# Scattering the first layer's tokens to slots, multiplying out its shared expert ahead of the experts, and loading results ahead of shared weights, in a two-layer fused kernel on Trainium2

## The chip, the cores and the metric

The kernel runs on one core of one Trainium2 chip. The metric is device time in microseconds of one execution, over three runs; the host only lays arrays out. The core has a matrix engine (PE, with its weight loads PEld), a vector engine (DVE), a scalar engine (ACT), a general engine (POOL), and a queue engine (SP) that here only starts DMA transfers. Each engine runs its own list of instructions in order and waits on semaphores for the others. A transfer started by SP, ACT or POOL runs on 16 shared DMA engines.

## The reference

There are 1024 tokens (4 sequences of 256) of width 256. Two layers follow each other, each a mixer and a feed-forward part with experts, everything in float32:

```
x = x + cross_attention(norm(x), ctx)            # 16 heads
x = x + experts0(norm(x))                        # 64 experts, top 4, 64 rows each at most
x = x + state_space_mixer(ctx, norm(x))          # scan over 256 steps, gated by norm(x)
x = x + experts1(norm(x))                        # 32 experts, top 4
```

The first feed-forward part is the place of most of the change:

```
scores = softmax(flat @ Wr + bias); topk_scores, topk_idx = top_k(scores, 4)
pos = place of the pair (token, choice) in its expert's queue; valid = pos < 64
xb[eid, pos] = flat[tok]                          # 64 experts x 64 slots, zeros elsewhere
yb = (silu(xb @ Wg) * (xb @ Wu)) @ Wd             # by expert
out[tok] += yb[eid, pos] * (w * valid)            # four rows for each token
out += shared expert of every token: silu(flat @ Sg) * (flat @ Su) @ Sd
```

The second one has the same shape with 32 experts of hidden width 96, no limit of rows, and a gate on the shared expert.

## The kernel before, in words

Tokens lie as 8 tiles of 128 (`TILES`); there are 32 columns of pairs (`KT` = 4 choices x 8 tiles). The first layer's experts take `moe0.steps` = 16 steps of 256 slots (four experts each), the second layer's 24 steps. One step is: four transposes of the step's tokens `xb` on PE (`turn`), a copy `xbT` on ACT, gate and up products (`gate_up0`), silu on ACT, a product on DVE (`hT`), the down product (`down0`), and a copy to `yb` on DVE (`copy_y`). POOL then stores `yb` with two indirect DMAs, 128 rows each, to a row list `row_put` in `results_dram` (`store`, L636 to L643). `yb` has four buffers (`STORES`), so `copy_y` of a step waits for the stores of the step four before. Expert weights `ew` and tokens `xb` have eight buffers (`AHEAD`).

**Routing.** DVE finds the top 4 and from them one number a pair, `slot_i` (L1692). It then compares its parts with patterns (`place_hot`, `block_hot`), and PE multiplies these out (`rows_of_slots`, L952) to the list which row lies in which slot: `row_put` and `row_get` (L1748 to L1750). Both are ready after `rows_ready`.

**Layer 0.** The normed tokens are first stored to `tokens0_dram` (SP, L444). After POOL's three products of the shared expert (L624), it waits for `rows_ready` and gathers the tokens of every slot with two indirect DMAs a step (`load`, L629): eight steps ahead, then one step's loads and one step's stores in turn. PE multiplies the shared expert's hidden part while this starts (`shared`, L913), then runs the experts, and the shared expert's output product (`shared_out`, L934) comes behind them. DVE adds it (`shared_added`, L1758), and combines the results, four rows a token (L1868). SP waits for `sh_y_done`, loads the second layer's shared weights (L496), then the results (`result_loads`, L490), then the second layer's gate and up weights (L457).

**Layer 1.** Here POOL scatters: as soon as `slots_ready` it writes the tokens to their slots in `slots1_dram` with 32 indirect DMAs (L669). The shared expert is multiplied out in the meantime, PE issues warming products (`keep_warm`, with counts in `WARM`) and ACT loads the first eight steps' tokens with plain DMAs (L1348) when all scatters have landed (`scattered`, `late_scattered`); SP loads the others (L466). Down weights come in two halves, the first behind `slots_ready`, the second behind `rows_ready` (L478 to L481).

## Time and profile before

| | us |
|---|---|
| device time, median of 3 runs (lowest to highest) | 648.75 (647.94 to 654.19) |
| device time of the profiled execution | 651.34 |
| its span, first to last instruction | 649.6 |
| PE busy in the span | 552.6 |
| DVE busy | 393.8 |
| ACT busy | 355.4 |
| POOL busy | 327.8 |

The profiled execution is 2.6 us slower than the median, and 1.7 us of its time lie outside the span. Busy shares are averages over stages: attention and the scan fill the first 314 us, layer 0's feed-forward part the stretch to about 452 us, the gating of the mixer a short one, and layer 1's feed-forward part the rest. A view in order of time gives start, duration, engine, line and operation, and in brackets how long the engine stood idle ahead of it and what released it. Many operations are recorded through a helper, so that ACT's lines all read L1147; they are told apart by their tiles.

### The profile page before, as it was taken

The numbers are of one execution on the slowest core, as the hardware profiler recorded it, in microseconds if no ns is written. First come the engines' busy times: TensorE is split into PE (matmuls) and PEld (weight loads), VectorE is DVE, ScalarE is ACT, GpSimd is POOL, SyncE is SP. The second block draws the span as 40 slices with busy tenths as digits, with TensorE's granted clock in tenths as the row PEclk, the third lists the DMA queues.
The fourth block names the chain that finished last, engine by engine and source line by source line (L and its number), as shares of the span: only waits on it lengthen the run. The fifth ranks groups of instructions, "written<-read, shape, count | busy, mean of one in ns | idle before, by whom it ended". The sixth has DMA issues, their size and how long they took to land.

```text
span 649.6 us, 10374 instructions
## 1 busy us (share of the span) xinstructions
PE 552.6 (85%) x3352; PEld 413.8 (64%) x3352; DVE 393.8 (61%) x1090; ACT 355.4 (55%) x846; POOL 327.8 (50%) x256
## 2 busy tenths in 40 slices
PE   6999998999999999997997977815999969999800
PEld 4965776787777777765553855715954856777500
DVE  3843245788788879999833742329756614745533
ACT  4856688998999988997314322004322205566402
POOL 1220002577787778885237677704017732666613
PEclk9999899999999999997979998966789978999955
DMA  8876900023223113220473782289306266442172
GB/s 281 280 278 260 330 0 1 2 92 104 66 68 126 65 65 131 66 66 0 162 317 96 240 325 77 72 272 367 109 27 176 97 186 199 150 146 85 44 228 95
DMA packets 53245, 93.34 MB, mean 144 GB/s; under 512 B 5552, under 2 KB 41800, under 8 KB 52944
## 3 DMA queue, kind: packets, MB, share of 16 engines
q1 hardware_dynamic: 44112, 75.05, 34.2%
q0 software_dynamic: 6912, 15.61, 7.2%
q10 hardware_dynamic: 2176, 2.10, 1.1%
q8 instruction: 25, 0.41, 0.3%
q14 instruction: 20, 0.16, 0.1%
HBM read 68.62 MB, written 27.39 MB: 148 GB/s over the span
## 4 chain that ended last, share of the span: by engine, by line


## 5 line engine op out<-in xcount | busy, mean ns | idle before, releaser
L639 POOL DMA_INDIRECT results_dram<-yb,row_put x80 | 80.7, 1009 | 55.9 <-issue 37.0
L598 POOL TENSOR_TENSOR y_ssm<-y_ssm,weighted 128x1024 f32<-128x1024 f32 x32 | 75.7, 2367 | 43.9 <-DVE weighted L1520 43.5
L1514 DVE TENSOR_TENSOR_SCAN bank<-bank,drive 128x512 f32<-128x512 f32 x64 | 78.5, 1227 | 1.9 <-POOL drive L579 0.2
L579 POOL TENSOR_TENSOR drive<-du_sb,b_bc 128x1024 f32<-128x1024 f32 x32 | 75.6, 2365 | 2.3 <-DMA c_bc<-bc_dram 2.1
L1147 ACT ACTIVATE sh_up<-bank 128x192 f32<-128x192 f32 (+2 forms) x56 | 21.9, 391 | 88.7 <-PE bank L929 54.2
L1147 ACT ACTIVATE probs<-probs,negmax 128x256 f32<-128x256 f32 x128 | 63.3, 501 | 7.9 <-DVE negmax L1493 7.8
L807 PE MATMUL bank<-vo_w,attT 128*128 128x256 f32 x256 | 62.5, 388 | 1.2 <-ACT attT L1147 0.7
L855 PE MATMUL bank<-probsT,ctxN_cur 128*128 128x512 f32 x128 | 60.9, 598 | 1.3 <-ACT probsT L1147 1.3
L799 PE MATMUL bank<-ctxT,qT 128*128 128x256 f32 (+1 forms) x256 | 62.0, 386 | 0.0
L793 PEld LDWEIGHTS bank<-xnT,qk_w 128*128 128x128 f32 x256 | 48.7, 190 | 18.9 <-issue 13.9
L793 PE MATMUL bank<-xnT,qk_w 128*128 128x256 f32 (+1 forms) x256 | 60.5, 379 | 0.0
L929 PE MATMUL bank<-xnT,shared_w 128*128 128x512 f32 x128 | 60.2, 630 | 0.0
L1147 ACT ACTIVATE xbT<-bank 128x512 f32<-128x512 f32 x40 | 23.8, 597 | 60.6 <-PE bank L973 60.4
L799 PEld LDWEIGHTS bank<-ctxT,qT 128*128 128x128 f32 x256 | 49.1, 193 | 9.4 <-ACT qT L1147 2.3
L1147 ACT ACTIVATE probs<-probs,rowinv 128x256 f32<-128x256 f32 x128 | 54.3, 499 | 0.4 <-DVE rowinv L1501 0.4
L1493 DVE CUSTOM_DVE_ANT_0 probs<-bank,mask_cur 128x256 f32<-128x256 f32 x128 | 46.5, 420 | 10.9 <-issue 10.9
L807 PEld LDWEIGHTS bank<-vo_w,attT 128*128 128x128 f32 x256 | 47.2, 195 | 7.6 <-ACT attT L1147 1.5
L1147 ACT ACTIVATE probsT<-bank 128x512 f32<-128x512 f32 x64 | 34.7, 594 | 29.0 <-PE bank L842 28.7
L711 PE MATMUL bank<-ident 128*128 128x128 f32 x192 | 29.4, 327 | 20.5 <-DMA xb<-results_dram 18.3
L1520 DVE TENSOR_TENSOR weighted<-bank,c_bc 128x512 f32<-128x512 f32 x64 | 44.3, 692 | 3.0
L929 PEld LDWEIGHTS bank<-xnT,shared_w 128*128 128x128 f32 x128 | 25.7, 204 | 30.7 <-issue 30.7
L1824 DVE COPY yb<-bank 128x512 f32<-128x512 f32 x40 | 27.5, 687 | 26.9 <-DMA results_dram<-yb,row_put 22.9
(198 smaller groups left out, 1133.8 us busy)
## 6 DMA issues: line engine op xcount, KB each, us to landing
ew<-in_experts_w SPq DMA_DIRECT2D x16, 768.0 KB, 8.6
b_bc<-bc_dram SPq DMA_DIRECT2D x16, 512.0 KB, 3.6
c_bc<-bc_dram SPq DMA_DIRECT2D x16, 512.0 KB, 4.7
slots_dram<-zeros SPq DMA_DIRECT2D x3, 2048.0 KB, 16.2
ew<-in_experts_gu SPq DMA_DIRECT2D x1, 6144.0 KB, 25.5
fold_w<-in_fold_w SPq DMA_DIRECT2D x8, 640.0 KB, 6.4
results_dram<-zeros SPq DMA_DIRECT2D x2, 2048.0 KB, 15.5
xb<-results_dram SPq DMA_DIRECT2D x8, 512.0 KB, 8.7
```

Of the source, the lines that this page charges most:

```text
L579: nc.gpsimd.tensor_tensor(drive[:, c, :], du_sb[:, c, :], b_bc[:, BC_BUF[j], :], ALU.mult).then_inc(drive_set, 1)
L598: nc.gpsimd.tensor_tensor(y_ssm[:, c, :], y_ssm[:, c, :], weighted[:, c, :], ALU.add).then_inc(y_added, 1)
L639: nc.gpsimd.indirect_dma_start(out=moe.results, out_offset=bass.IndirectOffsetOnAxis(ap=row_put[:, 2 * s + u:2 * s + u + 1], axis=0), in_= ...
L793: ins = mm(bank[into][:, j * SEQ:(j + 1) * SEQ], qk_w[:, hp, j, c, :], xnT[:, c, bass.ds(b * SEQ, SEQ)], start=(c == 0), stop=(c == DC - 1))
L799: ins = mm(bank[1 + j // 2][:, j % 2 * SEQ:(j % 2 + 1) * SEQ], qT[:, hp % 2, j * P:(j + 1) * P], ctxT[:, bass.ds(b * SEQ, SEQ)], start=Tru ...
L807: ins = mm(bank[6][:, a * D:(a + 1) * D], attT[:, hp % 2, (2 * j + a) * P:(2 * j + a + 1) * P], vo_w[:, hp, j, :], start=(hp == 0 and j == ...
L855: ins = mm(bank[TURNED_BANK][:], ctxN_cur[:, s, :], probsT[:, hp % 2, s, :], start=(s == 0), stop=(s == 1))
L929: ins = mm(bank[first + h][:], shared_w[:, w * 1024 + c * SHARED + j * P: w * 1024 + c * SHARED + (j + 1) * P], xnT[:, c, h * 512:(h + 1) ...
L1147: return nc.scalar.activation(out_, in_, func, **kw)
L1493: ins = v.tensor_tensor_reduce(out=probs[:, hp % 2, j, :], in0=bank[1 + j // 2][:, j % 2 * SEQ:(j % 2 + 1) * SEQ], in1=mask_cur[:, 0:SEQ], ...
L1514: v.tensor_tensor_scan(bank[STATE_BANK][:], bank[DECAY_BANK[h]][:], drive[:, c, r], 0.0, ALU.mult, ALU.add).then_inc(scan_done, 1)
L1520: v.tensor_tensor(weighted[:, c, r], bank[STATE_BANK][:], c_bc[:, BC_BUF[j], r], ALU.mult).then_inc(product_set, 1)
```

## The change

Layer 0 now works as layer 1 did. POOL scatters the tokens to `slots_dram`, one array for both layers, which is zeroed once; ACT loads the first eight steps, SP the other eight, each ahead of that step's weights. Six small DVE operations turn `slot_i` into the true slot, and the old number is kept as `code_i`. `shared_out` of layer 0 stands ahead of the experts, with 12 warming products behind it. SP loads the results ahead of the second layer's shared weights. The patterns for the comparison are two small ones, made at the start instead of at 30 us, and the compared arrays have another layout and place in memory (in `yb` and `xb`); thus both halves of the down weights of layer 1 can be loaded as soon as layer 0 is combined. `LATE_SCATTERS` is 4 instead of 8, and the warming ahead of layer 1's tokens 24 products instead of 22.

```diff
-WARM = {... "layer 1's tokens": 22}
-LATE_SCATTERS = 8
+WARM = {... "layer 0's tokens": 12, "layer 1's tokens": 24}
+LATE_SCATTERS = 4
...
+            def tokens(moe, s, k):
+                sp.wait_ge(moe.xt_done, s - (AHEAD - 1))
+                sp.dma_start(xb[:, k], dst_tokens(moe.tokens[bass.ds(s * STEP, STEP), :])
+                             ).then_inc(moe.tokens_loaded[k], 16)
...
-                sp.wait_ge(ln_out, TILES * 2)
-                sp.dma_start(dst_tokens(moe0.tokens), xn[:]).then_inc(moe0.tokens_stored, 16)
...
+                        tokens(moe0, s, k)
                         sp.wait_ge(moe0.y_done, s - (AHEAD - 1))
                         weights(s, k)
...
-                sp.wait_ge(moe1.slots_ready, 1)
+                sp.wait_ge(moe0.combined, DVE_TILES)
                 load(0)
-                sp.wait_ge(moe1.rows_ready, 1)
                 load(1)
...
+                result_loads(moe0)
                 sp.wait_ge(moe0.sh_y_done, 4)
                 sp.dma_start(shared_w[:], t["shared1_w"]).then_inc(ld_shared1, 16)
-                result_loads(moe0)
...
-                    for s in range(AHEAD, moe.steps):
-                        pool.wait_ge(moe.xt_done, s - AHEAD + 1)
-                        load(s)
-                        store(s - AHEAD)
...
+                pool.wait_ge(moe.slots_ready, 1)
                 if moe is moe0:
+                    pool.wait_ge(moe.slots_ready, 2)
+                pool.wait_ge(slots_zeroed, 16 * (ROWS1 // 2048))
+                for k in range(TOPK):
+                    for a in range(TILES):
+                        c = k * TILES + a
+                        nc.gpsimd.indirect_dma_start(
+                            out=moe.tokens, out_offset=bass.IndirectOffsetOnAxis(ap=slot_i[:, c:c + 1], axis=0),
+                            in_=xn[:, a, :], in_offset=None, bounds_check=moe.blocks * P - 1, oob_is_err=False,
+                        ).then_inc(moe.scattered if moe is moe0 or c < KT - LATE_SCATTERS else late_scattered, 16)
+                pool.wait_ge(moe.rows_ready, 1)
...
-                if moe is moe1:
-                    shared_out(moe)
+                shared_out(moe)
+                if moe is moe0:
+                    pe.wait_ge(moe.scattered, 16 * KT)
+                    pe.wait_ge(moe.sh_y_added, 4)
+                    pe.wait_ge(moe.rows_ready, 1)
+                    keep_warm(bank[7], WARM["layer 0's tokens"])
+                else:
...
                 experts(moe)
-                if moe is moe0:
-                    shared_out(moe)
...
+                else:
+                    act.wait_ge(moe.scattered, 16 * KT)
+                act.wait_ge(moe.rows_ready, 1)
+                for k in range(AHEAD):
+                    load_tokens(k, k)
...
+                code = slot_i
+                if moe is moe0:
+                    code = code_i
+                    steps.mark(v.tensor_copy(code[:], slot_i[:]))
+                    steps.mark(v.tensor_scalar(part_i[:, 0, :], slot_i[:], 1, E0 * CAP - CAP, ALU.logical_shift_right,
+                                               ALU.bitwise_and))
+                    steps.mark(v.tensor_scalar(part_i[:, 1, :], slot_i[:], KEY_STRIDE - 1, None, ALU.bitwise_and))
+                    steps.mark(v.tensor_scalar(part_i[:, 2, :], slot_i[:], CAP, DROPPED_SHIFT, ALU.bitwise_and,
+                                               ALU.logical_shift_left))
+                    steps.settle()
+                    steps.wait(v.tensor_tensor(part_i[:, 1, :], part_i[:, 1, :], part_i[:, 2, :], ALU.add))
+                    v.tensor_tensor(slot_i[:], part_i[:, 0, :], part_i[:, 1, :], ALU.add).then_inc(moe.slots_ready, 1)
...
-                v.tensor_tensor(place_hot[:], iota_pk[:], part_f[:, 1, :].unsqueeze(1).broadcast_to([P, P, KT]),
-                                ALU.is_equal).then_inc(moe.places_ready, 1)
+                v.tensor_tensor(place_hot, place_pattern[:].unsqueeze(1).broadcast_to([P, KT // 2, P, 2]),
+                                halves[:, 1].unsqueeze(2).broadcast_to([P, KT // 2, P, 2]), ALU.is_equal
+                                ).then_inc(moe.places_ready, 1)
...
+                shared_added()
                 if moe is moe1:
-                    shared_added()
                     rows()
...
-                if moe is moe0:
-                    shared_added()
-                    dve.wait_ge(moe.sh_y_added, 4)
```

On POOL, before, layer 0 from its shared products: `L631` gathers a step's tokens, `L639` stores results, 128 rows an instruction.

```order
L624 TENSOR_TENSOR hshT<-sh_silu,sh_up 128x512 x3
L631 DMA xb<-tokens_dram,row_get 128x256 x18
L639 DMA results_dram<-yb,row_put 4096x256 x2
L631 DMA xb<-tokens_dram,row_get 128x256 x2
L639 DMA results_dram<-yb,row_put 4096x256 x2
```

The same place on POOL in the change, where `L643` is the scatter and `L627` the store.

```order
L619 TENSOR_TENSOR hshT<-sh_silu,sh_up 128x512 x3
L643 DMA slots_dram<-xn,slot_i 6144x256 x32
L627 DMA results_dram<-yb,row_put 4096x256 x32
L658 TENSOR_TENSOR xr<-xr,xb 128x256 x8
L619 TENSOR_TENSOR hshT<-sh_silu,sh_up 128x512
```

Sixty-four indirect DMAs stay sixty-four, but all 32 of the first kind now stand ahead of the first store.

On PE, before, from the products that make the row list in layer 0 (`L958`) to the first steps of the experts.

```order
L958 MATMUL bank<-block_rows,place_hot 128x64 x32
L929 MATMUL bank<-xnT,shared_w 128x512 x16
L973 MATMUL bank<-ident,xb 128x128 x8
L990 MATMUL bank<-xbT,ew 64x64 x16
L973 MATMUL bank<-ident,xb 128x128 x4
```

The same place in the change.

```order
L931 MATMUL bank<-xb,yb 128x64 x32
L905 MATMUL bank<-xnT,shared_w 128x512 x16
L920 MATMUL bank<-shared_w,hshT 128x256 x32
L687 MATMUL bank<-ident 128x128 x12
L945 MATMUL bank<-ident,xb 128x128 x8
```

The shared expert's output (`L920`) and 12 warming products (`L687`) have come between the shared products and the first transposes.

On SP, before, from the layer's token store to the second layer's weights.

```order
L444 DMA tokens_dram<-xn 128x8x256
L439 DMA ew<-in_experts_w 128x1536 x8
L447 UNCONDITIONAL_BRANCH
L439 DMA ew<-in_experts_w 128x1536 x8
L447 REGISTER_ALU
L447 COMPARE_AND_BRANCH
L496 DMA shared_w<-in_shared_w 128x3072
L490 DMA head<-results_dram 128x4x256 x4
L490 DMA xb<-results_dram 128x4x256 x4
L457 DMA ew<-in_experts_gu 128x32x384
```

On SP in the change, the end of the loop over the last eight steps and what follows.

```order
L436 DMA xb<-slots_dram 128x2x256
L442 DMA ew<-in_experts_w 128x1536
L448 REGISTER_ALU
L448 COMPARE_AND_BRANCH
L488 DMA head<-results_dram 128x4x256 x4
L488 DMA xb<-results_dram 128x4x256 x4
L495 DMA shared_w<-in_shared_w 128x3072
L459 DMA ew<-in_experts_gu 128x32x384
```

Token loads stand between the weights of the last eight steps, and the shared weights stand behind the eight result loads.

## Rows read from the trace of the kernel before

**Rows 1.** In order of time, POOL, layer 0: start, duration, operation, [idle, releaser].

```profile
327.35 1.39 POOL L624 TENSOR_TENSOR hshT<-sh_silu,sh_up 128x512 f32<-128x512 f32 x1 [1.89 <-ACT sh_silu L1147]
335.57 1.23 POOL L631 DMA_INDIRECT xb<-tokens_dram,row_get  x1 [6.83 <-DVE row_get L1750]
...
362.60 1.02 POOL L639 DMA_INDIRECT results_dram<-yb,row_put  x1 [3.04 <-DVE yb L1824]
...
402.34 0.99 POOL L639 DMA_INDIRECT results_dram<-yb,row_put  x1 [0.30 <-issue]
...
421.68 0.99 POOL L639 DMA_INDIRECT results_dram<-yb,row_put  x1 [0.30 <-issue]
```

**Rows 2.** In order of time, from layer 0's last products to its combining.

```profile
411.09 13.98 PE L947 MATMUL bank<-shared_w,hshT 128*128 128x256 f32 x64
...
425.10 0.33 SPq L496 DMA_DIRECT2D shared_w<-in_shared_w  x1
...
434.34 3.63 DVE L1868 SCALAR_TENSOR_TENSOR xr<-head,wts,xr 128x256 f32<-128x256 f32 x8 [8.55 <-DMA head<-results_dram]
```

**Rows 3.** In order of time, layer 1, POOL: the first and the last of 32 scatters.

```profile
485.03 1.01 POOL L669 DMA_INDIRECT slots_dram<-xn,slot_i  x1 [3.38 <-DVE slot_i L1692]
...
526.91 0.98 POOL L669 DMA_INDIRECT slots_dram<-xn,slot_i  x1 [0.30 <-issue]
```

**Rows 4.** In order of time, layer 1, from token loads to the first store.

```profile
533.01 4.08 ACTq L1348 DMA_DIRECT2D xb<-slots_dram  x8
535.96 1.94 PE L973 MATMUL bank<-ident,xb 128*128 128x128 f32 x8 [6.44 <-DMA xb<-slots_dram]
...
537.26 1.27 ACT L1147 ACTIVATE xbT<-bank 128x512 f32<-128x512 f32 x2 [29.66 <-PE bank L973]
...
547.34 0.98 POOL L639 DMA_INDIRECT results_dram<-yb,row_put  x1 [19.45 <-issue]
```

**Rows 5.** By tile `slots_dram`, layer 1: all its transfers together.

```profile
DMA to landing us min/median/max: 2.4/2.8/8.4
```

**Rows 6.** DMA issues of 520 to 545 us: count, size of one, median to landing.

```profile
down_w<-in_experts_d SPq DMA_DIRECT2D x1, 1536.0 KB, 9.5
...
slots_dram<-xn,slot_i POOLq DMA_INDIRECT x7, 6.0
```

**Rows 7.** In order of time, layer 0's steps: first copies, then DVE alone.

```profile
354.95 1.07 ACT L1147 ACTIVATE xbT<-bank 128x512 f32<-128x512 f32 x2
...
361.09 0.69 DVE L1824 COPY yb<-bank 128x512 f32<-128x512 f32 x1 [0.16 <-PE bank L1004]
363.67 0.69 DVE L1824 COPY yb<-bank 128x512 f32<-128x512 f32 x1 [0.16 <-PE bank L1004]
...
376.90 0.69 DVE L1824 COPY yb<-bank 128x512 f32<-128x512 f32 x1 [3.07 <-DMA results_dram<-yb,row_put]
```

**Rows 8.** In order of time, POOL: second store of step 1.

```profile
369.23 1.00 POOL L639 DMA_INDIRECT results_dram<-yb,row_put  x1 [0.31 <-PE bank L973]
```

**Rows 9.** In order of time, end of layer 1.

```profile
619.11 0.98 POOL L639 DMA_INDIRECT results_dram<-yb,row_put  x1 [0.30 <-issue]
...
626.55 3.63 DVE L1868 SCALAR_TENSOR_TENSOR xr<-hshT,wts,xr 128x256 f32<-128x256 f32 x8 [10.72 <-DMA hshT<-results_dram]
```

**Rows 10.** By windows, PE in warming: window, length, busy (count), granted clock, DMA share, GB/s.

```profile
445.00:446.00 1.00, 1.00 (x7) 0.50 1.06 375
```

**Rows 11.** By windows, all engines, while layer 0's last eight weights load.

```profile
372.00:376.00 4.00, 4.00 (x75) 3.49 (x70) 1.58 (x11) 1.59 (x4) 3.08 (x4) 1.00 1.01 396
```

**Rows 12.** In order of time, DVE, making the row list, layer 0 then layer 1.

```profile
323.12 0.18 DVE L1724 TENSOR_SCALAR part_i<-slot_i 128x32 int32<-128x32 int32 x1
...
324.26 3.35 DVE L1737 TENSOR_TENSOR place_hot<-iota_pk,part_f 128x4096 bf16<-128x4096 bf16 x1
...
506.51 2.29 DVE L1737 TENSOR_TENSOR place_hot<-iota_pk,part_f 128x4096 bf16<-128x4096 bf16 x1
```

**Rows 13.** In order of time, PE, layer 0: shared products after the row list.

```profile
333.73 16.59 PE L929 MATMUL bank<-xnT,shared_w 128*128 128x512 f32 x32
```

More of the change, by code:

```diff
@@ L92 @@
 WARM = {"first loads": 6, "last sequence's norm": 10, "mixer's norm": 30, "layer 1's norm": 28,
-        "layer 1's tokens": 22}
-LATE_SCATTERS = 8
+        "layer 0's tokens": 12, "layer 1's tokens": 24}
+LATE_SCATTERS = 4
 TABLE_BANK = 0
@@ L627, in expert_tokens @@
             def expert_tokens(moe):
-                def load(s):
-                    for u in range(2):
-                        nc.gpsimd.indirect_dma_start(
-                            out=xb[:, s % AHEAD, u, :], out_offset=None, in_=moe.tokens,
-                            in_offset=bass.IndirectOffsetOnAxis(ap=row_get[:, 2 * s + u:2 * s + u + 1], axis=0),
-                            bounds_check=TOKENS - 1, oob_is_err=False).then_inc(moe.tokens_loaded[s % AHEAD], 16)
                 def store(s):
@@ L677, in combine @@
+                pool.wait_ge(moe.rows_ready, 1)
+                if moe is moe0:
+                    pool.wait_ge(zero_filled, 16 * (TOPK * TOKENS // 2048))
+                for s in range(moe.steps):
+                    store(s)
             def combine(moe):
@@ L942, in shared_out @@
                         pe.wait_ge(moe.sh_silu_done, 2 * SC)
-                    if a == TILES // 2 and moe is moe0:
-                        pe.wait_ge(moe.y_copied, moe.steps)
                     for j in range(SC):
```

120 lines of the change are left out of this document (45 added, 75 removed).

## The prediction

> **What bounds the kernel now.** I first read the page for the stages, then the views in order of time for the two feed-forward parts, engine by engine, since a wait there has an end. Up to the routing of layer 0 nothing on a waited path changes, so the sum begins there.
>
> In layer 0 the path is POOL's. It stands idle for 6.83 us until the row list is there, issues its first gather at 335.57, and from then on one indirect DMA about every 1.3 us; the first store goes at 362.60, the last at 421.68 [rows 1]. The 15 spacings from 402.34 to 421.68 make 1.289 us each, and the 64 DMAs take 87 us with one wait, of 3.04 us. PE, ACT and DVE can make a step in 2.58 us (copies at 361.09 and 363.67 [rows 7]), which is just what two stores cost POOL, 2 x 1.289. The output product of the shared expert takes PE 13.98 us beside the stores and holds no engine up but SP: it ends with SP's shared weights load at 425.10, and the results queue behind that. DVE combines from 434.34 [rows 2], 12.66 us behind the last store's issue. In layer 1, where nothing is ahead of the results, the same way takes 626.55 - 619.11 = 7.44 us [rows 9].
>
> In layer 1 the 32 scatters take 526.91 - 485.03 = 41.88 us from first to last issue, 31 spacings of 1.351 [rows 3]. The last is issued at 526.91, but ACT starts its loads at 533.01, 6.10 us later [rows 4]. Over the layer a transfer to or from the slots lands in 2.8 us; the seven scatters of 520 to 545 us take 6.0, beside the second half of the down weights, which lands in 9.5 [rows 5, 6].
>
> **The change, part by part.** I follow layer 0's new chain in the times of the trace before.
>
> *Start of the scatters.* They need the slots, not the row list. The six added DVE operations cost under 0.2 each by the row of `part_i`, some 1.2 us with their waits, so the slots are ready at about 324.4; POOL's third product ends at 327.35 + 1.39 = 328.74 and hides that [rows 1, 12]. First scatter: 328.74 + 0.30 (its gap before an issue) = 329.04, 6.5 us ahead of the first gather. The place comparison moves 1.2 us later, onto the third product, and here its time is 3.35 against 2.29 in layer 1 [rows 12]. If the product had to wait for its end (324.26 + 1.2 + 3.35 = 328.8) and ran its 1.39 then, the scatters would start 1.4 us later; I take 0, since the products met it before and kept to 1.39. By the Trainium skill, page "SBUF — State Buffer", section "Who interferes with whom", a DVE operation with two SBUF inputs excludes a POOL operation that reads SBUF for the whole instruction; that speaks for the later start, the sum would be 1.4 us higher by it, and no row here shows a full block of this pair.
>
> *The scatters.* The last is issued 31 spacings on. By layer 1: 329.04 + 41.88 = 370.92. The lower bound is the spacing of plain stores, 31 x 1.289 = 40.0, 1.9 us less. I take layer 1's, the same instruction.
>
> *Landing and loads.* Layer 0 has no big load in flight then; its first eight weights are long in. I take 3.0 us (the 2.8 and some to start), with layer 1's 6.10 as the upper and the least landing, 2.4, as the lower bound [rows 4, 5]. ACT loads from 373.9. PE's 12 warming products are 24 rows of the trace; at 7 a microsecond at the clock level 0.50 (1.2 GHz) [rows 10] they take 3.4 to 3.7 us, to 377.6; the first tokens are there 535.96 - 533.01 = 2.95 us after ACT's first load, at 376.9, and so hidden. From turn to copy layer 1 takes 537.26 - 535.96 = 1.30 [rows 4]: `xbT` at 378.9. From there to the first store layer 0 took 362.60 - 354.95 = 7.65 before [rows 1, 7]: 386.55, where before it was 362.60.
>
> *The stores.* Thirty-two without a gather between: the last is issued at 386.55 + 31 x 1.289 = 426.5, against 421.68: **+4.8 us**. This holds only while no store waits for a buffer. The cover for it is thin: a buffer's cycle is landing + copy 0.69 + POOL's pick-up 0.82 (362.60 - 361.78) + the two issues 2.33, and the four steps it may take are 10.3 us, so a landing may last 6.5 us. With weights loading (DMA share 1.01, 396 GB/s [rows 11]), step 1's second store, which ends at 370.23 [rows 8], freed its buffer at 376.90 [rows 7]: 6.7 us. I add 0.5 us for this. The bounds are 0 and, at a landing of 10 us for two and a half cycles, 2.5 x 3.5 = 8.8. By the Trainium skill, page "DMA: Bandwidth & Descriptors", section "Queues, rings and completion order", an engine serves its queue rows in turn, a packet each; by that, more bytes queued on SP do not make a store land later, and the sum keeps 0.5, where a landing that grew with SP's queue would give up to 8.8. The trace agrees so far: 6.7 us, with several weight loads queued.
>
> *Weights and tokens.* The eight late weights and now SP's eight token loads, 1 MB a step, wait for steps that run at 2.58 us. With the stores that is 8 x 1.3 MB = 10.5 MB, at 396 GB/s 27 us from about 384, so 411; the last step needs its own at about 420. Hidden by 9 us. The removed token store (1 MB) lay beside the shared products and costs nothing either way.
>
> *Shared output.* PE ends the shared products at 333.73 + 16.59 = 350.3 [rows 13], up to 1.5 later for the later row list, and 14 us of output product end at 366, 8 us ahead of the scatters' landing at 373.9. Hidden by that wait; without it, it would cost its 14 us. At the old place it was hidden too, beside the stores.
>
> *Results ahead of shared weights.* 7.44 instead of 12.66: **-5.2 us**. The shared weights are needed for layer 1's products some 45 us later.
>
> Layer 0 in sum: +4.8 + 0.5 - 5.2 = **+0.1 us**. Five microseconds of drain and start-up eat what the load order gives.
>
> *Layer 1.* Both halves of the down weights now load behind layer 0's combining, while no one waits for DMA, and are in when the scatters start or shortly after. The last scatter lands as undisturbed: 6.10 - 3.0 = **-3.1 us**. Its bounds are 0 and 6.10 - 2.4 = 3.7. The 24 warming products wait for 28 scatters and end just ahead of the tokens. The new patterns and their layout, the one operation less behind the row list and the shorter POOL start (the old patterns were written at 30 us, with POOL idle before and behind) lie on no waited path: 0.
>
> Sum: +0.1 - 3.1 = -3.0 us on the profiled execution's 651.34, so 648.3; the profiled one is 2.6 us above the median of the runs, and against the median 648.75 I get **645.8 us**.
>
> **The rivals.** *A, stores wait for buffers.* Speaks for it: 6.7 us against 6.5 allowed. Against: it was 6.7 only once DMA was full, and POOL issued its indirect DMAs as densely before. At landings of 8 to 10 us layer 0 grows by 2.5 x 1.5 = 3.8 to 8.8: 649 to 654.5.
>
> *B, slower by layer 1's start-up.* From last scatter to first store layer 1 takes 547.34 - 526.91 = 20.43 us [rows 3, 4]; I take 386.55 - 370.92 = 15.63. If the landing of scatters is slow by itself, not by the load beside it, layer 0 pays 3.1 more and layer 1 gains nothing: 645.8 + 6.2 = 652.0, slower than before. It decides from a first store 1.6 us or more later than mine together with an equal loss in layer 1. Against it: the 2.8 us.
>
> *C, the down load is not what layer 1 waits for*, but something else puts the same wait there, so the change does not do what it can: layer 1 gains 0, the sum is 648.9.
>
> *D, more is won.* Spacings of 1.289 in layer 0 and 1 (-1.9 each), landings of 2.4 (-0.6 each): 645.8 - 5.0 = 640.8. For it: most spacings are 1.29, the long ones are few. Against: layer 1 showed them with the same instruction.
>
> **How the numbers follow.** Chances: my forecast, within 643 to 648.5, 0.50; A 0.16; B 0.12; C 0.10; D 0.12. The range 641 to 652.5 leaves out the upper third of A, a few of B's and the lowest of D's, and what I have not seen, together 2 in 10. Changes of under 1% (6.5 us) cannot be told from none here. Faster by over 1%, below 642.3: most of D, 0.11. Slower, above 655.2: A's worst and B with late scatters, 0.08. Within 1%: 0.81.
>
> **What would show it.** First scatter 6 to 7 us before the old first gather; 41 to 42 us to the last; first store 15 to 16 us after it; stores 1.29 apart with no wait of `yb` copies for stores beyond 0.5 us in all; 7.4 us from last store to combining; in layer 1, ACT's loads about 3 us after the last scatter. The forecast is wrong if copies of `yb` wait for stores by microseconds, if ACT's loads still start 6 us behind, or if steps wait for weights.

## The result, and the profile after

| | before | after |
|---|---|---|
| device time, median (lowest to highest), 11 runs each, us | 649.82 (646.86 to 654.19) | 643.93 (639.13 to 646.21) |
| device time of the profiled execution | 651.34 | 643.61 |
| its span | 649.6 | 641.9 |

The ratio is 0.9899, with an interval of 0.9863 to 0.9936: 6 us less, just at the edge of the 1% that the prediction takes as the least difference, and the interval reaches to both sides of it. Forecast were 3.0 us less and 645.8 us. The time lies in the forecast's range, but twice as much was won as the sum had.

All times in the next rows come from the kernel after. First POOL and DVE while the routing ends, in order of time (start, duration, engine, line, operation, idle time ahead and its releaser). The rows of before are [rows 1, 12].

```profile
319.82 1.27 POOL L619 TENSOR_TENSOR hshT<-sh_silu,sh_up 128x512 f32<-128x512 f32 x1 [4.09 <-ACT sh_silu L1118]
...
326.79 2.23 POOL L619 TENSOR_TENSOR hshT<-sh_silu,sh_up 128x512 f32<-128x512 f32 x1 [2.17 <-ACT sh_silu L1118]
329.20 1.43 POOL L643 DMA_INDIRECT slots_dram<-xn,slot_i  x1 [0.18 <-issue]
...
370.16 0.97 POOL L643 DMA_INDIRECT slots_dram<-xn,slot_i  x1 [0.30 <-issue]
383.66 0.97 POOL L627 DMA_INDIRECT results_dram<-yb,row_put  x1 [12.53 <-DVE yb L1814]
...
423.48 0.97 POOL L627 DMA_INDIRECT results_dram<-yb,row_put  x1 [0.30 <-issue]
```

```profile
323.48 1.17 DVE L1712 TENSOR_SCALAR part_i<-code_i 128x32 int32<-128x32 int32 x1
324.57 0.17 DVE L1713 TENSOR_SCALAR part_i<-code_i 128x32 int32<-128x32 int32 x1
...
325.61 2.29 DVE L1726 TENSOR_TENSOR yb<-place_pattern,part_f 128x4096 bf16<-128x4096 bf16 x1
```

The slots are there at 323.45, but POOL's third product ends at 329.02, so the scatters begin behind it, as forecast (329.04 against 329.20). The product took 2.23 us where the two ahead of it took 1.27 and 1.26, and it ends 1.1 us behind the place comparison (the third line), which ends at 327.90. A product that stands still until then and runs its 1.1 to 1.26 us behind it fits these times. The other way round, DVE's first integer operation took 1.17 us beside POOL's second product (323.36 to 324.62) and the same kind 0.17 behind it.

Now PE and ACT between the scatters' landing and the first steps, in order of time.

```profile
330.12 1.11 PE L931 MATMUL bank<-xb,yb 128*128 128x64 bf16 x32 [1.09 <-DVE xb L1734]
331.06 13.98 PE L905 MATMUL bank<-xnT,shared_w 128*128 128x512 f32 x32
344.88 13.98 PE L920 MATMUL bank<-shared_w,hshT 128*128 128x256 f32 x64
372.39 4.57 PE L687 MATMUL bank<-ident 128*128 128x128 f32 x24 [13.54 <-DMA slots_dram<-xn,slot_i]
376.80 1.04 PE L945 MATMUL bank<-ident,xb 128*128 128x128 f32 x8
```

```profile
372.37 4.08 ACTq L1319 DMA_DIRECT2D xb<-slots_dram  x8
377.44 1.08 ACT L1118 ACTIVATE xbT<-bank 128x512 f32<-128x512 f32 x2 [27.67 <-PE bank L945]
```

The shared expert's output lies in a gap, as forecast: PE is through at 358.9 and then waits 13.54 us for scatters. ACT's loads start 2.21 us behind the last scatter. The granted clock by windows (window, length, busy time of PE, PEld, DVE, ACT, POOL with counts, clock, DMA share, GB/s):

```profile
374.00:378.00 4.00, 3.84 (x27) 3.60 (x25) 0.00 (x0) 0.56 (x2) 0.00 (x0) 0.77 0.91 289
378.00:382.00 4.00, 3.82 (x73) 3.39 (x74) 2.05 (x12) 1.68 (x5) 0.00 (x0) 1.00 0.87 288
```

The stores, by the tile `yb`, over layer 0's steps: who waited for a copy into it, and how long a store took to land.

```profile
who waited for it (us, times):
  POOL results_dram L627: 12.8, 2
...
DMA to landing us min/median/max: 2.3/4.4/6.9
```

In the same view the copies wait for PE alone (14 of 16), never for a store. The end of layer 0, in order of time, against [rows 2], and layer 1 against [rows 3, 4, 9]:

```profile
425.78 2.03 SPq L488 DMA_DIRECT2D head<-results_dram  x4
...
433.94 1.37 SPq L495 DMA_DIRECT2D shared_w<-in_shared_w  x1
```

```profile
430.89 3.63 DVE L1854 SCALAR_TENSOR_TENSOR xr<-head,wts,xr 128x256 f32<-128x256 f32 x8 [11.36 <-DMA head<-results_dram]
```

```profile
482.87 1.01 POOL L643 DMA_INDIRECT slots_dram<-xn,slot_i  x1 [3.34 <-DVE slot_i L1666]
...
524.54 0.97 POOL L643 DMA_INDIRECT slots_dram<-xn,slot_i  x1 [0.30 <-issue]
539.42 0.97 POOL L627 DMA_INDIRECT results_dram<-yb,row_put  x1 [13.91 <-DVE yb L1814]
```

```profile
527.01 4.03 ACTq L1319 DMA_DIRECT2D xb<-slots_dram  x8
531.22 1.08 ACT L1118 ACTIVATE xbT<-bank 128x512 f32<-128x512 f32 x2 [25.73 <-PE bank L945]
```

Where the 7.7 us between the two spans lie. Layer 0 is counted from the last output of the first phase, POOL's last `y_ssm`: it starts at 313.93 before and at 313.39 after (0.5 us less, in a stretch where only the making of the patterns and places in memory changed). From there to the combining before took 434.34 - 313.93 = 120.41 us and after 117.50: **-2.9**. From the combining to the first scatter of layer 1 it is 50.69 and 51.98: **+1.3**, which the change did not make (below). From first to last scatter 41.88 and 41.67, from last scatter to first store 20.43 and 14.88: **-5.6**. The stores take 71.77 and 72.33, from there to the combining it is 7.44 and 6.95; both together leave +0.1. Sum: -0.5 - 2.9 + 1.3 - 0.2 - 5.6 + 0.1 = -7.8, the difference of the spans within 0.1.

### The profile page after: what moved, and what is told of

The parts are those of the page before. It is cut to its first block, busy times and chain, and to the rows that moved or that the text cites. A ratio compares the mean times of both kernels' runs of the same rounds, so it can differ in the third digit from the quotient of the medians.

```text
span 641.9 us, 10445 instructions
## 1 busy us (share of the span) xinstructions
PE 543.3 (85%) x3380; PEld 406.8 (63%) x3380; DVE 392.9 (61%) x1094; ACT 355.4 (55%) x846; POOL 321.9 (50%) x255
## 4 chain that ended last, share of the span: by engine, by line
## 5 line engine op out<-in xcount | busy, mean ns | idle before, releaser
L627 POOL DMA_INDIRECT results_dram<-yb,row_put x80 | 79.4, 993 | 61.1 <-DVE yb L1814 43.0
L593 POOL TENSOR_TENSOR y_ssm<-y_ssm,weighted 128x1024 f32<-128x1024 f32 x32 | 75.4, 2359 | 42.8 <-DVE weighted L1494 42.5
L643 POOL DMA_INDIRECT slots_dram<-xn,slot_i x64 | 65.7, 1026 | 22.4 <-issue 19.1
L687 PE MATMUL bank<-ident 128*128 128x128 f32 x220 | 34.6, 332 | 44.0 <-DMA xb<-results_dram 22.5
L687 PEld LDWEIGHTS bank<-ident 128*128 128x128 f32 x220 | 33.7, 246 | 44.9 <-issue 22.9
L905 PE MATMUL bank<-xnT,shared_w 128*128 128x512 f32 x128 | 58.9, 619 | 0.0
```

The lines of the kernel that those rows point to most:

```text
L593: nc.gpsimd.tensor_tensor(y_ssm[:, c, :], y_ssm[:, c, :], weighted[:, c, :], ALU.add).then_inc(y_added, 1)
L627: nc.gpsimd.indirect_dma_start(out=moe.results, out_offset=bass.IndirectOffsetOnAxis(ap=row_put[:, 2 * s + u:2 * s + u + 1], axis=0), in_= ...
L643: nc.gpsimd.indirect_dma_start(out=moe.tokens, out_offset=bass.IndirectOffsetOnAxis(ap=slot_i[:, c:c + 1], axis=0), in_=xn[:, a, :], in_of ...
L687: mm(free_bank[:, 0:P], ident[:], ident[:], start=True, stop=True)
L905: ins = mm(bank[first + h][:], shared_w[:, w * 1024 + c * SHARED + j * P: w * 1024 + c * SHARED + (j + 1) * P], xnT[:, c, h * 512:(h + 1) ...
```

## The experiments

Each was timed in five rounds with the kernel before on the same chip, in three groups. That kernel's median was 649.10 us beside the first repeat, results behind, results first and late down weights; 650.07, on another chip, beside the early output, no warming, the old stride and the first of the two runs on POOL's products; and 650.25 beside the other four. Between groups only the ratios can be compared. L0 below is the time from the first phase's last output to layer 0's combining in the profiled execution: 120.4 us in the kernel before, 117.5 in the changed one. It is steadier than the whole, since the first phase alone varies by 5 us between profiled executions.

### The changed kernel again

> The changed kernel once more, beside the others on the same chip. Both theories: about 6 us under the kernel before, with the last scatter to ACT's first load in 2.2 to 2.5 us in both layers, and first copy of tokens to first store 6.2 us in layer 0 and 8.2 us in layer 1.

> The changed kernel once more, as the measure for the three others on the same chip. 0.9896 of the kernel before, as in the first repeat, within 0.004; the combining of layer 0 begins 117.5 us behind the last output of the first phase (117.44 and 117.50 in its two profiles so far).

Measured: 642.03 us, ratio 0.9896 (0.9851 to 0.9942), and 643.28 us, 0.9888 (0.9845 to 0.9931). The gain is 1% each time. L0 was 117.4 and 118.8. The two views of PE's clock in the middle, behind the gating of the mixer, first of the profiled execution after, then of the last repeat, show why a single profile has 2 to 4 us of play:

```profile
468.00:472.00 4.00, 4.00 (x11) 2.45 (x11) 2.46 (x17) 0.00 (x0) 0.00 (x0) 0.50 1.11 208
```

```profile
468.00:472.00 4.00, 4.00 (x35) 3.76 (x34) 0.42 (x2) 0.89 (x3) 0.00 (x0) 1.00 1.11 214
```

Both have PE busy all through, but at 0.50 (1.2 GHz) a group of eight shared products takes 6.48 us and at 1.00 (2.4 GHz) 3.68 us, and from combining to first scatter it is 51.98 us in the one and 48.18 in the other. The +1.3 above is of this kind. The last repeat also shows that layer 1's first step has play of its own: from first copy to first store it took 9.51 us there, against 8.20 and 8.17 in the two other profiles of this kernel.

### Results behind the shared weights again

```diff
-                result_loads(moe0)
                 sp.wait_ge(moe0.sh_y_done, 4)
                 sp.dma_start(shared_w[:], t["shared1_w"]).then_inc(ld_shared1, 16)
+                result_loads(moe0)
```

> The changed kernel with the shared weights of layer 1 loaded ahead of the results again. My prediction's term: 5.2 us slower, as in the kernel before. Rival: with the shared output already multiplied out ahead of the experts, what SP waits for is long done, so the load is issued at about 400 us, behind the last weights, and is over before the results: 0 us; then it was the early shared output, not the order, that took the load from the way of the results.

Measured: 642.81 us, 0.9883 (0.9833 to 0.9933); no difference to the repeat. SP, in order of time:

```profile
401.66 0.33 SPq L494 DMA_DIRECT2D shared_w<-in_shared_w  x1
426.79 2.03 SPq L488 DMA_DIRECT2D head<-results_dram  x4
```

The shared weights are issued at 401.66, right behind the last experts' weights: with the output product done by 359 their wait is long over, and they lie out of the results' way in either order. From last store (424.47) to combining (431.92) it is 7.45 us. So in this kernel the order of the loads does nothing, against the prediction's 5.2 us; the early output has already given them.

### The kernel before, results first and nothing else

```diff
+                result_loads(moe0)
                 sp.wait_ge(moe0.sh_y_done, 4)
                 sp.dma_start(shared_w[:], t["shared1_w"]).then_inc(ld_shared1, 16)
-                result_loads(moe0)
```

> The kernel before with only the two SP steps swapped: results ahead of layer 1's shared weights. Theory: last store to combining 7.4 instead of 12.7 us, so 5 us faster than the kernel before. Rival, the wait moves on (shared weights late for layer 1's products or results held up otherwise): less than 2 us.

Measured: 644.44 us, 0.9913 (0.9880 to 0.9947). L0 is 115.4, which is 5.0 less than before, and last store to combining 427.98 - 420.43 = 7.55. One moved line gives 5 us where the output is late. Its layer 0 is 2.1 us *shorter* than that of the changed kernel, the first sign that the scatter costs something.

### The changed kernel with the output behind the experts

```diff
-                shared_out(moe)
+                if moe is moe1:
+                    shared_out(moe)
...
                 experts(moe)
+                if moe is moe0:
+                    shared_out(moe)
```

DVE's additions move with it, and the banks of PSUM are as before.

> The changed kernel with layer 0's shared output behind the experts again, results still ahead of the shared weights. If the order of the loads alone frees the results, as the prediction had it, nothing changes but the clock: PE stands idle from 345 to 372 us and starts its first steps at the lower clock or after a wait, 0 to 1 us. Rival: its 14 us of products run beside the last steps, where scatters have left the steps one store behind another, and the output is ready some 3 us behind the last store, still ahead of the results: 0. Second rival: the four additions on DVE come when the results are there, and the combining starts 3 us later.

Measured: 643.31 us, 0.9898 (0.9866 to 0.9931), as much as the changed kernel beside it. In the profile it is not quite nothing. The first and the last of DVE's four additions, and the combining:

```profile
424.46 0.69 DVE L1761 TENSOR_TENSOR xr<-xr,bank 128x512 f32<-128x512 f32 x1 [2.76 <-PE bank L922]
...
434.82 0.69 DVE L1761 TENSOR_TENSOR xr<-xr,bank 128x512 f32<-128x512 f32 x1 [2.77 <-PE bank L922]
435.54 3.63 DVE L1862 SCALAR_TENSOR_TENSOR xr<-head,wts,xr 128x256 f32<-128x256 f32 x8
```

PE's output products run from 420.81 to 434.79, behind its last step, and the combining waits for the fourth addition: it begins 9.86 us behind the last store (425.68) instead of 7.41, the second rival's way, 2.4 us where it had 3. PE's clock stays at 1.00 from 420 to 438, where it falls to 0.50 in the changed kernel; whether that gives the 2.4 us back is open, and the medians can't tell it. With the results first, then, moving the output ahead is worth 2.4 us in the profile and nothing that the times show (0.9898 against 0.9888).

### The kernel before, output ahead of the experts

The same move as in the change, but with gathers:

```diff
+                shared_out(moe)
+                if moe is moe0:
+                    pe.wait_ge(moe.sh_y_added, 4)
                 ...
                 experts(moe)
-                if moe is moe0:
-                    shared_out(moe)
```

> The kernel before with only layer 0's shared output product moved ahead of the experts. Theory: with gathers, the experts could start beside them at 350 us, and 14 us of product ahead of them put the first store and all later ones off by about 12 us, while the shared weights are out of the way of the results (5.2 us won): about 7 us slower than the kernel before. Rival, POOL is the bound anyway and hides the product: 5 us faster.

Measured: 654.05 us, 1.0081 (1.0046 to 1.0116): the only version that is slower than before. The first store comes 7.9 us later than in the kernel above with results first (369.21 against 361.30, with the first phase's ends 0.2 us apart), where 12 were expected. PE's 13.98 us come ahead of steps whose tokens are there, but 4.5 us of them lie where PE had waited anyway, and the first step behind them takes 6.16 us instead of 7.65. From last store to combining it is 7.35 us. So the kernel is 4 to 5 us slower than the kernel before, where 7 were expected. Behind a scatter the same products are free, as the prediction had it.

### All of the change but the scatter

This is the kernel before with its gathers and its late output, and with everything else: results first, patterns and their layout, memory, down weights behind the combining, 4 late scatters and 24 warming products in layer 1.

> The kernel before with all of the change but the scatter: layer 0's tokens go to one tensor and are gathered by row as before, and its shared output stays behind the experts; results go ahead of the shared weights, the patterns, their layout and the memory are new, the down weights load behind the combining. My theory: the scatter cost layer 0 about 2 us (117.5 us to the combining against 115.4 where only the results were moved ahead) and layer 1's gain comes from the memory, so this kernel is 2 us faster than the changed one, about 640.5 where that has 642.5; combining 115 to 116 us behind the first phase's last output, ACT's loads 2.5 us behind layer 1's last scatter. Rival: the gathers, which pay for a later first transfer, want the row list earlier than the new layout gives it, and the two are equal within 1 us. Second rival: the scatter is worth its place, and this kernel is 2 us slower.

Measured: **634.89 us, 0.9771 (0.9731 to 0.9811)**, 8.4 us faster than the changed kernel beside it (643.28) and the fastest of all: four times the gain that I expected of it over the changed kernel. L0 is 110.8, 6.7 to 8.0 less than the changed kernel's. With results first and the old patterns it was 115.4; so the new patterns and layout give 4.6 us here. PE in order of time, first with the old layout (the kernel with results first), then with the new one:

```profile
328.50 4.12 PE L958 MATMUL bank<-block_rows,place_hot 128*128 128x64 bf16 x32 [0.25 <-DVE block_rows L1743]
332.44 16.59 PE L929 MATMUL bank<-xnT,shared_w 128*128 128x512 f32 x32
```

```profile
326.72 1.11 PE L953 MATMUL bank<-xb,yb 128*128 128x64 bf16 x32 [0.25 <-DVE xb L1742]
327.67 13.98 PE L924 MATMUL bank<-xnT,shared_w 128*128 128x512 f32 x32
```

Two terms show: the row products take 1.11 us instead of 4.12, and the 32 shared products behind them 13.98 instead of 16.59, because the clock does not fall. The windows of the two kernels, old layout first:

```profile
330.00:335.00 5.00, 5.00 (x25) 3.52 (x24) 0.66 (x4) 0.00 (x0) 0.72 (x1) 0.59 0.96 397
335.00:340.00 5.00, 5.00 (x10) 2.18 (x9) 0.12 (x1) 1.08 (x2) 3.78 (x5) 0.72 0.29 86
```

```profile
330.00:335.00 5.00, 5.00 (x13) 2.17 (x12) 0.69 (x1) 1.27 (x3) 4.09 (x4) 1.00 0.81 310
```

Together 5.6 us. The place comparison is no part of it: it took 3.36 us in both kernels. With gathers both terms are on the path: ACT's last silu of these products and its table loads stand ahead of the first `xbT`, which comes 35.45 instead of 41.06 us behind the last output. One microsecond is lost again in the first step, which now begins with the clock at 0.50 and takes 8.69 us instead of 7.65:

```profile
346.00:350.00 4.00, 3.00 (x38) 2.59 (x38) 1.65 (x7) 1.61 (x5) 3.08 (x4) 0.50 0.35 104
```

With scatters the two terms end in PE's gap of 13.5 us and give nothing. The rest of the way from 0.9913 to 0.9771 is layer 1: its last scatter to first store takes 15.2 us instead of 20.5. Of these 5.3 us, 3.7 are ACT's earlier loads (2.49 us behind the last scatter instead of 6.23) and 1.6 the first step (8.40 instead of 9.99).

The price of the scatter stands in the same two profiles, this one's numbers against the changed kernel's, from the first phase's last output: to the first indirect DMA 19.03 against 15.81 us; from there to the first store 25.11 (329.85 to 354.96) against 54.46 (329.20 to 383.66); from first to last store 59.13, with gathers between them, against 39.82; to the combining 7.52 against 7.41. Sums: 110.8 and 117.5. The scatter starts earlier and frees the stores of the gathers, but no step can begin before all 32 have landed, and from the last scatter to the first store 13.50 us pass, in which POOL issues nothing. In the kernel with gathers POOL has one wait of 0.98 us between its first gather and its last store, besides the 0.3 us before each issue. The output's place isn't the cause: with it behind the experts the scatter kernel took 643.31 us.

### Down weights as late as before

```diff
-                sp.wait_ge(moe0.combined, DVE_TILES)
+                sp.wait_ge(moe1.slots_ready, 1)
                 load(0)
+                sp.wait_ge(moe1.rows_ready, 1)
                 load(1)
```

> The changed kernel with the two loads of layer 1's down weights back behind the slots and behind the row list. Theory: the second load, beside the last scatters, makes them land late (about 6 us from last issue to ACT's first load instead of 2.5), and the idle PE then begins the experts at the clock's low level (first copy to first store 10 us instead of 8.2): 3.6 + 1.9 = 5.5 us slower than the changed kernel. Rival, the place of the load is of no matter: 0 us. Rival, only the landing counts: 3.6 us.

Measured: 647.15 us, 0.9981 (0.9951 to 1.0010), 5.1 us slower than the repeat: nearly the whole gain of the changed kernel is gone. The way is not quite the one of before. ACT and PE, layer 1, in order of time:

```profile
525.68 4.02 ACTq L1320 DMA_DIRECT2D xb<-slots_dram  x8
531.81 0.60 ACT L1119 ACTIVATE xbT<-bank 128x512 f32<-128x512 f32 x1 [30.12 <-PE bank L946]
```

```profile
523.24 8.02 PE L688 MATMUL bank<-ident 128*128 128x128 f32 x48 [10.96 <-DMA slots_dram<-xn,slot_i]
```

ACT's loads start 4.94 us behind the last scatter (520.74) instead of 2.47; about 6 were expected. The warming products wait for 28 scatters that land late too, so they end at 531.3, and the first `xbT` comes 6.13 us behind the loads instead of 4.21. The second term of the expectation did not come: the first step took 8.17 us, not 10. So the profile has 2.5 us of landing and 1.9 of late warming, 4.4 in all. The landing shows beside it: the median of layer 1's last scatters is 6.0 us before [rows 6]. In the DMA issues of 505 to 535 us it is this in the changed kernel, then with late down weights:

```profile
slots_dram<-xn,slot_i POOLq DMA_INDIRECT x16, 2.4
```

```profile
slots_dram<-xn,slot_i POOLq DMA_INDIRECT x14, 4.8
```

Rival C, that the down load is not what layer 1 waits for, is refuted. But putting it back brings only 2.5 of the 3.6 us by which the kernel before was later; `LATE_SCATTERS`, which stayed at 4, was not tried by itself.

### No warming products

```diff
-        "layer 0's tokens": 12, "layer 1's tokens": 24}
+        "layer 0's tokens": 0, "layer 1's tokens": 0}
```

> The changed kernel without the warming products ahead of the tokens of either layer. Theory: the first steps run at the clock's low level, so first copy to first store takes about 7.6 us instead of 6.2 in layer 0 and 10 instead of 8.2 in layer 1, while in layer 0 the copy itself comes up to 0.8 us sooner: 2.5 us slower than the changed kernel in all. Rival, the clock is of no matter there, since POOL sets the pace: 0 us.

Measured: 645.61 us, 0.9922 (0.9891 to 0.9954). That is 0.3% above the ratio of the changed kernel, which the intervals can't tell from none; 2.5 us were expected. The profile has both sides of it in layer 0: without them the first `xbT` comes 4.12 us behind ACT's loads instead of 5.07, but the first step then takes 7.66 us instead of 6.22, in a window at the low clock (no warming products):

```profile
378.00:382.00 4.00, 4.00 (x67) 3.55 (x68) 1.48 (x10) 1.47 (x3) 0.00 (x0) 0.58 1.04 349
```

From loads to first store it is 11.78 us without and 11.29, 11.38 and 12.58 with them. In layer 0 they bring nothing certain. In layer 1 the first store comes 12.85 us behind the loads without, and 12.41, 12.37 and 13.71 with them in the three profiles of the changed kernel; the first step took 8.65 us, not the 10 that were expected. There, too, nothing certain is shown.

### The old stride of the place pattern

```diff
-        place_hot = ....rearrange("p (c t q) -> p c t q", t=P, q=2)
+        place_hot = ....rearrange("p (t c q) -> p c t q", t=P, q=2)
```

> The changed kernel with the compared array laid out in memory with a stride of 64 bytes between the 128 places that one weight load reads, as in the kernel before, instead of 4. My prediction: 32 row products take about 4.1 us again in layer 0 instead of 1.1, and this is hidden: 0 us. Rival, the quick row list is part of what was won more than forecast: 2 to 4 us slower than the changed kernel.

Measured: 646.30 us, 0.9939 (0.9910 to 0.9967). The row products take 2.20 us, not the 4.1 that were expected and that the full old layout takes. Most of these 2.20 us ran at the granted clock 0.50, where the new layout takes 1.86 (in the first run of the next experiment), so this row alone does not separate stride and clock. Layer 1's products do: at 1.00 in both kernels they take 2.19 us with the old stride against 1.55. The comparison takes 3.62 us instead of 2.29 in layer 0:

```profile
326.88 3.62 DVE L1726 TENSOR_TENSOR yb<-place_pattern,part_f 128x4096 bf16<-128x4096 bf16 x1
...
332.61 2.20 PE L931 MATMUL bank<-xb,yb 128*128 128x64 bf16 x32 [2.32 <-DVE xb L1734]
```

POOL's third product waits for that comparison too, and the first scatter comes 17.03 us behind the first phase's last output instead of 15.81. L0 is 118.4. Of the some 3 us by which the ratio is worse, the profile shows 0.9 in layer 0 and 1.2 in layer 1's scatters; neither is beyond the spread of single profiles, and the intervals overlap.

### Two of POOL's three products on DVE

```diff
-EARLY_H = 3, 1
+EARLY_H = 1, 1
...
+                if moe is moe0:
+                    shared_h(moe.early_h, moe.early_h + 2)
```

The added lines stand behind the writing of the slots.

> The changed kernel with POOL making one product of layer 0's shared hidden part instead of three; DVE makes the other two, behind the slots. Theory: the scatters then wait for the slots alone, not for the third product, so they start some 4.5 us sooner (about 324.7 in the times of the changed kernel's first profile instead of 329.2), and all of layer 0 with them: 4.5 us faster than the changed kernel. Rival: DVE's later row list holds PE back in the shared products by so much that the output product ends behind the scatters: less than 1 us is won, or something is lost.

> The changed kernel with one of POOL's three products of the routing left to it and two on DVE behind the slots, once more beside the changed kernel itself. If the first run was no accident (0.9856 against 0.9896 of the kernel before), it is 2 to 3 us faster than the changed kernel: scatters begin 11.1 us behind the last output instead of 15.8, their spacing is 1.37 instead of 1.32. Rival: within 0.5 us of it, the first result being the chip's scatter.

Measured: 639.91 us, 0.9856 (0.9815 to 0.9897), and 640.55 us, 0.9845 (0.9800 to 0.9890), which is 2.7 us faster than the changed kernel beside it. The intervals overlap in each pair, but both runs agree, and layer 0 is shorter in both profiles: L0 is 114.1 and 115.2. The first expectation had 4.5 us. POOL, in order of time (the second run):

```profile
325.25 1.18 POOL L643 DMA_INDIRECT slots_dram<-xn,slot_i  x1 [3.39 <-issue]
...
329.37 3.03 POOL L643 DMA_INDIRECT slots_dram<-xn,slot_i  x1 [0.30 <-issue]
```

The scatters begin 11.1 us behind the last output instead of 15.8. The fourth takes 3.03 us, beside the place comparison of 329.26 to 331.54, so a scatter's issue is held up as a product is; from first to last scatter it is 42.5 and 42.9 us instead of 41.0, and 1.6 to 1.9 us of the 4.7 go back so. With scatters the third product on POOL was the bound, as the prediction had it.

This kernel also has the new layout's row products behind a longer wait of PE. PE, in order of time (the second run):

```profile
332.79 1.11 PE L931 MATMUL bank<-xb,yb 128*128 128x64 bf16 x32 [2.99 <-DVE xb L1736]
333.74 15.67 PE L905 MATMUL bank<-xnT,shared_w 128*128 128x512 f32 x32
```

## Why the prediction was right or wrong

**First scatter.** 329.04 forecast, 329.20 measured; counted from the last output, 0.7 us late. The step that failed is "the products met it before and kept to 1.39". In the kernel before the third product began only 0.26 us ahead of the comparison's end (327.35 against 327.61) [rows 1, 12], so it hardly met it. The one that did was the second, which began 0.34 us ahead of the comparison (324.26) and ended at 325.47:

```profile
323.92 1.55 POOL L624 TENSOR_TENSOR hshT<-sh_silu,sh_up 128x512 f32<-128x512 f32 x1 [2.29 <-ACT sh_silu L1147]
```

The comparison beside it took 3.35 us instead of 2.29: the block stood in the rows of before, with POOL ahead and DVE held up. The sum read it as the comparison's own length. The rule of the Trainium skill, page "SBUF — State Buffer", section "Who interferes with whom", was set aside for this reading. By it the two exclude each other for a whole instruction, and the trace of the changed kernel agrees: POOL's third product took 2.23 us against 1.26 and ended 1.1 us behind the comparison. It cost 0.7 and not 1.4 us, since the comparison, now behind the second product, took 2.29 us, not 3.35, and so ended 0.4 us before the time that the sum had for it, and the product needed 1.1 us behind it, not 1.39.

**Scatters.** 41.88 us forecast, 40.96 measured (31 x 1.321): mis-sized by 0.9, towards rival D. Layer 1's own spacing stayed at 41.67, so its longer time was not the late down load.

**Landing.** 3.0 us forecast, 2.21 measured: mis-sized by 0.8; layer 1 has 2.47. The lower bound, 2.4, was nearer.

**Warming and turning.** 5.0 us forecast from ACT's loads to `xbT` and 5.07 measured, which is luck: the warming products took 4.57 us, not 3.4 to 3.7, and from turn to copy it was 0.64 us (376.80 to 377.44), not 1.30. The term also has play: 4.12 without warming products, 6.36 in the last repeat.

**The first step.** "From there to the first store layer 0 took 7.65 before" was the largest miss of layer 0: it took 6.22. PE had waited before that step, and the clock was low in it; the kernel before, PE in order of time, then by windows:

```profile
355.68 1.62 PE L990 MATMUL bank<-xbT,ew 128*64 128x64 f32 x32 [4.48 <-ACT xbT L1147]
```

```profile
354.00:358.00 4.00, 2.32 (x36) 2.18 (x36) 1.95 (x8) 2.29 (x5) 3.08 (x4) 0.77 0.38 100
```

With warming products in that place it is 1.00. Two kernels show this step by itself: with the output products just ahead of it the kernel before took 6.16 us, and without warming products the changed one took 7.66. In layer 1 the step took 10.08 us before and 8.20 after, so in this pair of profiles a third of layer 1's gain was not forecast. There the cause is less sure: the same changed kernel took 9.51 in the last repeat, and 8.65 without warming products.

**Stores.** 31 x 1.289 forecast, 39.82 us or 31 x 1.285 measured. The 0.5 us for buffers that are not free was 0: the median landing was 4.4 us, the longest 6.9, with 6.5 allowed. Rival A did not come. By the Trainium skill, page "DMA: Bandwidth & Descriptors", section "Queues, rings and completion order", an engine takes its queue rows in turn, packet by packet; the trace agrees so far that the longest landing was no longer with eight steps' tokens and weights queued on SP (6.9 us) than with the weights alone (7.3 in the kernel with results first, 6.6 in the one without the scatter). The median did grow, from 2.8 and 2.4 in those two to 4.4.

**Results.** 7.44 us forecast, 7.41 measured, for the wrong reason. The step "results ahead of shared weights: -5.2" names the order, and the runs showed that the early output alone does it too: 7.45 us with it and the old order. The new order alone gives 7.55 in the kernel with gathers, but 9.86 with scatters, where the late additions then hold up the combining. So once the output is early, the order adds nothing.

**Shared output.** Forecast to end at 366, 8 us ahead of the scatters' landing; it ended at 358.9, 13.5 us ahead of it. Hidden, as forecast, and with more to spare, since the row products took 1.11 us and the shared products 13.98 instead of 16.59.

**Layer 0 in sum.** +0.1 forecast, -2.9 measured: +0.7 - 0.9 - 0.8 + 0.1 - 1.4 - 0.5 = -2.8 from the terms above, and stores and results make up -0.2. Four of the five misses went the same way. The first step was taken from a place of before where the clock was low; the landing and the spacing were taken near their upper values.

**Layer 1.** -3.1 forecast for the landing, -3.6 measured (6.10 to 2.47). The bound of 3.7 held. That the late down weights are a cause is shown by putting them back, which costs 2.5 us of landing; the other 1.1 no run shows by itself. The first step's 1.9 us came on top in this pair of profiles.

**Patterns and layout.** 0 forecast; "on no waited path" is right for a kernel with scatters, apart from the comparison, whose end holds up POOL's third product (0.7 us here, 1.2 more with the old stride). But this part gives 4.6 us if the scatter is left out.

**The rivals.** B (slower by layer 1's start-up) is out: in both layers ACT loads within 2.5 us of the last scatter. D (more is won) is what partly happened; the sum of its terms is 5.0, of which 2.4 came (0.9 and 0.2 by spacings, 0.8 and 0.5 by landings); the rest was in none of its terms, and the largest part of it is the first step of both layers.

What the edits are worth, as far as the runs show it: results out of the shared weights' way 5 to 6 us; earlier down weights about 5; the patterns and layout 4.6 with gathers, next to nothing with scatters. Together that is the 15 us by which the kernel with gathers beats the one before. The scatter with its early output **loses 8.4 us** of them: by the profiles 4.6 that the layout could not give and 2.1 on top of that in layer 0. The other 1.7 no profile assigns; it is within what the first phase and the middle vary by. The prediction did not ask this: it priced each part against the kernel before, and the scatter's +4.8 us stood in it beside gains that do not need the scatter.

## What to carry to other kernels

A change of several parts should be judged part by part even when the whole is faster: here the scatter costs 8.4 us and is carried by the loads that were moved with it. Ask of each edit that is "off the path" what path it was taken off by; a faster product is worth nothing ahead of a wait that another edit has put there. And take a step's duration from a place with the same clock: behind a wait of PE layer 0's first step took 7.65 to 8.69 us here, behind products 6.16 to 6.22.

## What the runs showed of the hardware

- PE's granted clock can fall with PE busy throughout. With the old layout layer 0's row products took 4.08 to 4.12 us, and in all three profiles the clock had fallen to 0.50 by their end; the 32 shared products behind them took 16.59, 16.59 and 15.51 us. With row products of 1.11 us and a wait of at most 1.09 us ahead of them it stayed at 1.00 in all eight profiles (13.98 us). A wait of PE does it too: with 1.11 us of row products behind a wait of 2.99 us the shared products took 15.67. In the middle of the kernel the same program had 0.50 in one execution and 1.00 in another in the same window, with PE busy in both, and the stretch around it differed by 3.8 us.
- The layout of the two operands alone changes 32 small products. The 96-column ones of layer 1 took 1.55 us packed and 2.19 with the old stride of one operand, both at the clock 1.00, and 5.78 with the old layout of both. The 64-column ones of layer 0 took 1.11, 2.20 (mostly at 0.50, where packed ones took 1.86) and 4.12.
- A comparison of 2.29 us with both inputs in SBUF lengthened a POOL product by 1.0 us, and an indirect DMA's issue on POOL by 2.1 us (3.03 instead of 0.97). POOL's product in turn lengthened a small integer operation on DVE from 0.17 to 1.17 us, and a comparison that began behind it from 2.29 to 3.35.
- ACT's loads, which wait for all scatters to land, begin 2.2 to 2.5 us behind the last one when no large load is in flight, and 4.9 to 6.2 us behind it beside a load of 1.5 MB on SP's queue.
